# Loading a skewed bias table in two halves of heads instead of at once

### What does this kernel compute?

```python
qkv = x @ qkv_w.T
qkv = qkv.reshape(B, S, 3, N_HEAD, HEAD_DIM)
...
bias = emb_weight[_rel_buckets(S)]          # [256, 256, 16], depends on key minus query only
bias = bias.transpose(2, 0, 1)[None]
scores = jnp.einsum('bhqd,bhkd->bhqk', q, k) * scale + bias
attn = jax.nn.softmax(scores, axis=-1)
a = jnp.einsum('bhqk,bhkd->bhqd', attn, v)
return a @ o_w.T
```

### What does the change do?

The 8 loads of all 16 heads become 2 x 8 loads of 8 heads each. Half 0 is issued where all were issued before. Half 1 is issued after SyncE has waited for step V0 of the first tile of the second sequence, half 0. Each half has its own semaphore; VectorE waits for that of a half at the first S1 of that half in the first sequence.

```diff
@@ sync engine
             sp.wait_ge(line_stored, 16)
-            for b in range(SKEW):
-                askew = bass.AP(tensor=d["line"].tensor, offset=P - 1 - b,
-                                ap=[[REL - SKEW, P // SKEW], [P // SKEW * REL, HEADS], [1, STRIP]])
-                sp.dma_start(bias[b::SKEW, :, :], askew).then_inc(bias_loaded, 16)
+
+            def load_bias(half):
+                heads = slice(half * HALF, (half + 1) * HALF)
+                for b in range(SKEW):
+                    askew = bass.AP(tensor=d["line"].tensor, offset=half * HALF * (P // SKEW) * REL + P - 1 - b,
+                                    ap=[[REL - SKEW, P // SKEW], [P // SKEW * REL, HALF], [1, STRIP]])
+                    sp.dma_start(bias[b::SKEW, heads, :], askew).then_inc(bias_loaded[half], 16)
+
+            load_bias(0)
             for to, src in ((gate_w[:, :], d["gate_w"]),
                             (expert_bias[:, :], d["expert_bias"].unsqueeze(0).broadcast_to([P, EXPERTS]))):
                 sp.dma_start(to, src).then_inc(route_loaded, 16)
 
+            sp.wait_ge(*outs0_full.after(("V0", QT, 0)))
+            load_bias(1)
             sp.wait_ge(*bank_full.after(("P0", TILES - 1)))
             sp.dma_start(w_out[:, :], d["w_out_1"]).then_inc(w_out1_loaded, 16)
@@ vector engine, S1
-                    if shifted1.number[step] == 0:
-                        dve.wait_ge(bias_loaded, 16 * SKEW)
+                    if s == 0 and pair == 0:
+                        dve.wait_ge(bias_loaded[half], 16 * SKEW)
```

More of the change, by code:

```diff
@@ L342, in network @@
             sem(x) for x in ("w_out0_loaded", "w_out1_loaded", "ffn_loaded", "emb_loaded"))
-        line_stored, bias_loaded, route_loaded, stored = (
-            sem(x) for x in ("line_stored", "bias_loaded", "route_loaded", "stored"))
+        line_stored, route_loaded, stored = (sem(x) for x in ("line_stored", "route_loaded", "stored"))
+        bias_loaded = [sem(f"bias_loaded{half}") for half in range(2)]
         w_hi_ready = marks("w_hi_ready", ("w0", "w1", "we"))
```

### What did one profiled run look like?

One profiled execution on the slowest core, in us unless ns is written; L12 is line 12 of the kernel. 1 busy time (PEld: TensorE's weight loads), 2 busy tenths in 40 slices (PEclk: granted clock), 3 DMA queues, 4 the chain that ended last, 5 costly groups with the idle time before them and its releaser, 6 DMA issues.

```text
span 210.1 us, 5314 instructions; the slowest of 8 cores (205.8 to 210.1 us)
## 1 busy us (share of the span) xinstructions
PE 195.7 (93%) x1850; PEld 164.3 (78%) x1850; DVE 165.2 (79%) x583; ACT 146.0 (69%) x400; POOL 82.8 (39%) x112
## 2 busy tenths in 40 slices
PE   7999999999996999899998999999999999999980
PEld 6877897898675888567685977877666999999960
DVE  2269999889999239989999979898891687867773
ACT  4165766747787112999778899969999499757730
POOL 1169314592350061702001100744313647965761
PEclk9999999999999699999999999999999999999998
DMA  5796000899994005003000000070419200750001
GB/s 130 166 209 159 5 2 11 106 154 256 203 202 84 3 16 198 0 3 112 5 0 2 3 0 0 13 254 2 153 12 304 90 2 3 221 181 3 2 2 50
DMA packets 11354, 17.43 MB, mean 83 GB/s; under 512 B 1600, under 2 KB 8256, under 8 KB 11328
## 3 DMA queue, kind: packets, MB, share of 16 engines
q1 hardware_dynamic: 11040, 16.57, 32.4%
q10 hardware_dynamic: 288, 0.52, 1.0%
HBM read 16.27 MB, written 0.82 MB: 81 GB/s over the span
## 4 chain that ended last, share of the span: by engine, by line
PE 58%; DVE 23%; issue 7%; ACT 5%; POOL 5%; POOLq 0%; DVEq 0%; ACTq 0%
PE shared L714 7%; PE shared L579 5%; DVE e L1119 4%; PE outs L586 4%; PE outs L699 4%; DVE e L1131 3%; PE shared L581 3%; PE shared L580 3%; ACT e L984 3%; PE scores L771 3%; PE turned L681 3%; PE scores L657 2%; PE outs L806 2%; PE shared L739 2%; PE turned L787 2%
## 5 line engine op out<-in xcount | busy, mean ns | idle before, releaser
L984 ACT ACTIVATE e<-e,neg_max 128x256 f32<-128x256 f32 x64 | 31.8, 507 | 0.5 <-DVE neg_max L1119 0.5
L947 ACT ACTIVATE pT<-turned 128x512 f32<-128x512 f32 (+1 forms) x48 | 26.0, 595 | 3.6 <-PE turned L787 3.2
L1334 POOL TENSOR_TENSOR h_lo<-pT,h_hi 128x256 fp32r<-128x256 f32 x33 | 23.6, 739 | 9.8 <-ACT h_hi L1023 9.7
L1119 DVE CUSTOM_DVE_ANT_0 e<-scores,bias 128x256 f32<-128x256 f32 x64 | 23.3, 421 | 2.2 <-PE scores L771 1.9
L1314 POOL TENSOR_TENSOR rstd<-var_eps,minus_half 128x1 f32<-128x1 f32 (+1 forms) x12 | 7.1, 596 | 35.1 <-DVE var_eps L1148 35.0
L1131 DVE TENSOR_SCALAR e<-e,inv_sum 128x256 f32<-128x256 f32 x64 | 19.8, 352 | 1.1
L579 PE MATMUL shared<-xT_hi,w_hi 128*128 128x256 f32 x64 | 20.0, 312 | 0.6 <-DVE xT_lo L1073 0.3
L714 PE MATMUL shared<-w_out,oT 128*128 128x128 f32 x128 | 17.1, 294 | 2.6 <-issue 2.4
L771 PE MATMUL scores<-kT,qT 64*128 64x256 f32 x128 | 18.2, 401 | 1.1 <-DVE neg_max L1119 1.0
L714 PEld LDWEIGHTS shared<-w_out,oT 128*128 128x128 f32 x128 | 16.2, 207 | 3.3 <-issue 3.2
L1309 POOL TENSOR_TENSOR experts_lo<-raw,experts_hi 128x384 fp32r<-128x384 f32 x9 | 9.0, 1029 | 24.4 <-ACT experts_hi L916 24.4
(11 more groups left out here) (215 smaller groups left out, 572.9 us busy)
## 6 DMA issues: line engine op xcount, KB each, us to landing
bias<-line_scratch SPq DMA_DIRECT2D x8, 384.0 KB, 12.5
raw<-in_w_qkv SPq DMA_DIRECT2D x10, 256.0 KB, 8.1
v<-comb_scratch SPq DMA_DIRECT2D x4, 512.0 KB, 5.3
qT<-comb_scratch SPq DMA_DIRECT2D x4, 512.0 KB, 7.9
raw<-in_experts SPq DMA_DIRECT2D x3, 576.0 KB, 4.0
raw<-in_experts SPq DMA_DIRECT2D x2, 768.0 KB, 4.1
w_out<-in_w_out SPq DMA_DIRECT2D x2, 512.0 KB, 4.2
raw<-in_w_qkv ACTq DMA_DIRECT2D x2, 256.0 KB, 4.3
```

What stands on the lines that cost most here:

```text
L947: act.activation(pT[0:rows, b, part], turned[0:rows, part], ACT.Copy).then_inc(ready.sem, 1)
L984: ins = act.activation(part, part, ACT.Exp, bias=neg_max[:, b, c:c + 1], scale=-1.0, accum_out=prob_sum[:, b, c:c + 1])
L1119: dve.tensor_tensor_reduce(e[:, b, c * SEQ:(c + 1) * SEQ], scores[:, par, qt * SEQ:(qt + 1) * SEQ], bias[:, half * HALF + 2 * pair + par, ...
L1334: pool.tensor_tensor(h_lo[:, g % RING, :], h[:, g % 3 * SEQ:(g % 3 + 1) * SEQ], h_hi[:, g % RING, :].bitcast(F32), ALU.subtract).then_inc( ...
```

### How fast was the old version?

| what | value |
| --- | --- |
| time, median of 3 (lowest, highest) | 212.44 us (211.83, 212.74) |
| profiled execution: span of the slowest core (core 5) | 210.1 us |
| spans of the 8 cores | 205.8 to 210.1 us |
| PE / DVE / ACT / POOL busy | 93% / 79% / 69% / 39% |
| bias loads | 8 of 384 KB, issued 45.0 to 52.4 us, 8.4 to 15.0 us from issue to landing |
| DMA queue q8, kind "instruction" | 15 packets, 0.25 MB |
| PE instructions shown | 1850 matmuls and 1850 weight loads |

### What did the forecast say?

TensorE was taken to set the pace where the change acts. The slowest core was to end near 206.3 instead of 210.1 us; of these 3.8 us, 3.0 were kept, giving 209.4 us, 8 times in 10 between 207.9 and 212.6.

### Faster or slower?

Run time went down by 1.5%.

| what | before | after |
| --- | --- | --- |
| time, median of 4 (lowest, highest) | 212.59 us (211.83, 214.96) | 208.58 us (207.76, 209.75) |
| ratio of the times, 95% interval | | 0.9851 (0.9807 to 0.9895) |
| profiled execution: span of the slowest core | 210.1 us (core 5) | 206.0 us (core 1) |
| spans of the 8 cores | 205.8 to 210.1 us | 204.9 to 206.0 us |

In a later set of runs, where the kernel before had a median of 210.94 us, the same change took 207.94 us, a ratio of 0.9887 (0.9817 to 0.9957). One run of the change in that set was disturbed (229.0 us) and is left out of the ratio.

What follows compares the result with a forecast made beforehand.

Steps and rivals of the forecast that it cites:

- The bias load costs bandwidth, not a wait for the table: Nothing waits for the bias, first read at 83.2 us; its load fills the DMA engines until about 65 us.
- The stop without a named releaser is an instruction fetch: TensorE's stop 2 matmuls into P0 of the third tile, 0.23 to 2.70 us, is a fetch behind bias packets.
- Asked for near 60 us, counted as 247 matmuls and weight loads before the stop: 15 instruction packets cover 3700 matmuls and weight loads, some 247 each, so the fetch before P0's stop falls at about 60 us.
- The first half ends near 58 us and the second runs from 63 to 74 us: 1.5 MB leave the early bias load, 7 us at 205 GB/s; the fetch falls into the hole between the halves.
- Core 5 saves 2.43 us of stop and 1.53 us of slow matmuls, and the slowest core ends near 206.3 us: In P0 of the third tile core 5 saves about 4.0 us; the slowest core ends near 206.3 instead of 210.1 us.
- Part of it is taken up by VectorE's quantising: VectorE's quantising, ending at 68.4 us, takes up part of the gain: of 3.8 us, 3.0 are kept.
- The way to slower: the fetch is asked for only at 63 to 66 us and meets the second half: The second half stands before the fetch on every core; P0's stop grows by 2 us: 214.4 us; chance of slower 0.11.

### Why was the prediction right?

Main cause: in the kernel before, TensorE ran out of instructions. A fetch that was due at about 60 to 61.5 us moved only at 63.3 to 66.3 us, while the packets of the bias load filled the DMA engines, and TensorE stopped for 0.23 to 2.70 us on all eight cores, two matmul rows into P0 (the output projection of layer 0's attention) of the third tile. The change leaves the engines without data from 58.0 to 60.7 us, by core, until 63 us; the fetch goes through at 60.1 to 61.2 us, and no core stops there: the slowest span fell from 210.1 to 206.0 us and the time from 212.59 to 208.58 us.

- *The bias load costs bandwidth, not a wait for the table.* Right as to the table; what the traffic cost was the lateness of one 16 KB packet. The table is first read at 83.2 us before and 78.1 us after on core 5. With heads 8 to 15 never loaded the kernel took 208.46 us, beside 207.94 us for the change.
- *The stop without a named releaser is an instruction fetch.* Right, and shown in two ways. The DMA records have one instruction packet that begins 2.5 to 2.9 us before TensorE goes on, on all eight cores before the change, and on the 14 cores that stopped when the loads were split without the wait or with an earlier one. And with 6 matmuls fewer at the start of the kernel before, which are 12 matmul rows of the profile, the stop moved exactly 12 rows on, on each of the four cores that still had one. That each of the 15 instruction packets has 16,384 bytes goes with what the Trainium skill says in "Runtime: NRT & Kernel Launch", Instruction fetch mechanics: instructions come in blocks of 16 KiB, the next fetched while the current one runs. It also says that the cost of a block's end is mostly hidden; here it was up to 2.70 us of stop.
- *Asked for near 60 us, counted as 247 matmuls and weight loads before the stop.* Right to about 1 us. Counting 247 rows back gives 58.3 to 59.4 us on the eight cores. With free DMA engines the packet moved at 60.1 to 61.2 us, some 220 rows before the stop. The request itself is in no record; the packet bounds it from above.
- *The first half ends near 58 us and the second runs from 63 to 74 us.* Right: on core 5 the first half ended at 58.04 us and the second ran from 63.05 to 72 us. On other cores the first half ended as late as 60.7 us, so the hole was just wide enough.
- *Core 5 saves 2.43 us of stop and 1.53 us of slow matmuls, and the slowest core ends near 206.3 us.* Right: it ended at 206.0 us. Core 5 itself gained 5.2 us, over the 4.0 us of the sum; 0.85 us of the rest is that it came to this P0 at 65.11 us instead of 65.96 us, which is scatter, as another core came 0.63 us later. In part the hit is luck: the sum takes 1.53 us from a fall of the clock that one profiled core in eight showed.
- *Part of it is taken up by VectorE's quantising.* This step failed: nothing was. VectorE's reads of the bias began 5.1 us earlier on core 5 and the span was 5.2 us shorter, and on seven of the eight cores the first read came earlier by more than the stop had lasted. The 0.8 us that were held back for it brought the predicted gain to 3.0 us; two sets measured 4.0 us (212.59 to 208.58) and 3.0 us (210.94 to 207.94). That the reduced gain fits the second set is no merit of the reserve, as the two medians of the kernel before differ by 1.65 us.
- *The way to slower: the fetch is asked for only at 63 to 66 us and meets the second half.* It did not happen in any profile. The fetch after it did meet the second half and moved as late as 73.17 us, without a stop behind it.

Split into halves but with no wait, the stop was back on eight cores and the ratio to the kernel before was 0.9975 (0.9922 to 1.0028). So the time at which the transfers stand in the way brings the gain, not their size.

Why the median gain varied between 3.0 and 4.0 us stays open in part. The time is that of the slowest of eight cores, and in the profiles a core whose stop was followed by a dip of its clock set it: one core of eight in the profile of the kernel before and one in that of the split without the wait. The other runs fit this, though they have no trace of where the clock fell. In 14 of the 40 later runs of the kernel before, one core had a mean granted clock of 0.965 to 0.984 (core 5 in the profile had 0.988), and in 13 of them it was the slowest core; their median was 212.2 us, that of the other 26 was 210.1 us. In the 24 runs behind the ratios of the change and of the kernel without the second half no core was under 0.988. So the change probably takes away falls of the clock together with the stops, and how many runs of a set have one moves the median of the kernel before.

### What carries over to other kernels?

When an engine stops in the middle of a run of equal instructions, with no releaser, at the same instruction on all cores and just behind a heavy load, suspect a late instruction fetch: look for the instruction packet in narrow windows of the DMA view, and move the place by taking a few instructions away at the start. A load of several megabytes that nobody needs soon can be cut so that the queues are empty when the fetch is due, here some 220 matmul and weight-load rows or 5 us before its instructions are needed. The fetch need not be on time to be in time: TensorE went on 2.5 to 2.9 us after the packet began to move, so one that moved 3.6 us ahead of need (61.27 us, in the kernel with the earlier wait) cost nothing. An edit at the start of a kernel moves the place of the stop as well; what that alone is worth was not measured.

### What did the hardware show that was not expected?

- One instruction packet moved 2.5 to 5.4 us after the point in TensorE's work at which it moves when the DMA engines are free, though it lies on a queue of its own (q8, the bias load being on q1). The Trainium skill, in "DMA: Bandwidth & Descriptors", Queues, rings and completion order, says that a DMA engine takes turns between queues after each packet. There a packet is a group of descriptors, some 9 to 17 as a rule and 64 at most. On core 5, 882 records of the profile, some 55 for each of 16 engines, passed between 60 and 66 us ahead of the instruction packet. If each record is one descriptor, which no run here shows, that is several groups of the usual size but less than one of the largest, so the trace neither bears the rule out nor refutes it. The packet itself, once it moved, took 0.9 to 1.4 us before and after the change.
- A stop of 2.43 us was followed by some 3 us at half the clock, 1.2 GHz, on one core of eight (0.50 between 70 and 72 us on core 5 of the kernel before), while core 1 with the same stop and core 3 with one of 2.70 us kept the full clock. What decides that was not tried.
- The issue of the 16 half-size loads without the wait took until 57.9 us, and that of the 8 whole ones until 52.4 us, for the same bytes. The later last issue did not change the stop.
